# Two-layer network kernel: early loads, a start with three expert banks, a new table of offsets, and no unread products

## The chip, the cores and the metric

The kernel runs on one core of a Trainium2 chip. The metric is device time in microseconds (us) for one execution. The kernel before took 2360.18 us (median of two runs, 2356.75 and 2363.62).

## The reference, cut to what matters

Sixteen sequences of 512 tokens with 128 channels go through two layers. Each layer multiplies a mixer (layer 0: an RWKV-6 recurrence, layer 1: attention with 16 heads) by the silu of a mixture of eight experts, of which each token uses its top two.

```python
xn = _layernorm(x)
s = _L0_attn_ref(xn, ...)        # token shift, five lora mixes, r k v g, decay, wkv6, group norm, Wo
g = _silu(_L0_ffn_ref(xn, ...))  # top 2 of 8: W3[e] @ (silu(W1[e] x) * (W2[e] x)), weighted by softmax
x = x + s * g
xn = _layernorm(x)
s = _L1_attn_ref(xn, ...)        # 16 heads of 8 channels, softmax over all tokens
g = _silu(_L1_ffn_ref(xn, ...))  # sigmoid gates, top 2 of 8, plus one shared expert
x = x + s * g
```

(In the kernel one batch is one sequence, 512 tokens.)

## The kernel before, in words

**Steps.** The work is cut into steps named (batch, layer, kind, ...): 262 of them for each batch on each engine's list. `due_times()` gives each step a due time from a period and some forty constants, `PLAN` sorts them, and `order(engine)` sorts each engine's own list by due time + `LATER[engine][kind]` + `NUDGE[engine][(slot(batch), layer, kind, ...)]`. Each engine then runs its list in that order, first in, first out, waiting on semaphores. So the tables of numbers alone decide what stands behind what. `slot` says which row of the table a batch uses: batches 0 and 1, the middle ones by parity, and batches 14 and 15.

**Layer 0 of a batch.** `load` (SP) brings the sequence in, `norm` and `normx` normalise it (DVE, with a power on POOL), `normT` transposes it on PE, `route` makes the router's scores. When two batches (a duo) are routed, `rank` (PE) and three `place` steps (DVE) compute where each token's row goes; the `index` cast on line 2229 is the last of them. `scatter` then writes 8 pieces for each batch into a DRAM buffer `xs_d`, sorted by expert, with indirect DMAs from POOL; a `rest` (a power on eight columns, `pause_sb`, line 1798) stands ahead of every third piece. `fetch` (SP) reads sorted rows back, `xT` transposes them.

**Expert units.** The 23 blocks of 128 rows of a duo go in pairs: `up`, `gate` (line 1405, 4 products of 128x128 each) and `down` (line 1423). ACT takes tanh of `up` (line 1665), DVE multiplies (line 2001), DVE multiplies by `gate` (line 2009), PE runs `down`, ACT copies it to `y_sb` (line 1672). All three go through one PSUM bank, `bank_x`. Weights come from DRAM by `weights` steps on SP (lines 1299 to 1301) into a ring of four; a load waits for the `down` that used the slot. `yout` writes results to DRAM, `gather` (POOL, indirect) reads them back, `combine` and `finish` end the layer.

**The mixer of layer 0**: `mixin`, five `lora`, `decay`, `proj`, `value`, then `diag`, `pair`, five `level`, `cross...`, `wkvsum`, `wkv`, `wkvT`, `finish`, all through `bank_mix`, with POOL and ACT in between (`decays`). **Layer 1** has `smax` (line 1565, into `bank_s`, emptied by a DVE maximum), `soft` (line 1583, into `bank_st`, emptied by ACT's exp) and `pv` (line 1597).

**Unread products.** The table `IDLE` puts matrix products of a constant (128x256, line 1349) ahead of some steps, 246 in all, nearly all at the program's start. Nothing reads them.

**Loads.** SP issues the first sequence, three small constants, 12 loads for the mixer (`mix_loads`, line 1230), the zero fill of the two `xs_d` buffers (line 1232), the shared expert (line 1234), and only then the second sequence (line 1244).

Of the kernel before, what the change touches and what calls it, by code (L numbers as in the profile page):

```python
# [27 lines left out]
ALU = mybir.AluOpType  # L28
# [3 lines left out]
P = 128  # L32
# [15 lines left out]
DUO = 2  # L48
DT = DUO * NT
# [14 lines left out]
IDLE_WIDE = 256  # L64
# [65 lines left out]
        (0, 0, 'cross128'): 19.377, (0, 0, 'cross256'): 16.553, (0, 0, 'cross512', 0): 20.519, (0, 0, 'cross512', 1): 16.836, (0, 0, 'decay'): -1.814,  # L130
        (0, 0, 'diag'): -6.166, (0, 0, 'down', 0): -27.555, (0, 0, 'down', 1): -8.479, (0, 0, 'down', 2): -14.477, (0, 0, 'down', 3): -5.684,
        (0, 0, 'down', 4): 0.551, (0, 0, 'down', 5): 7.752, (0, 0, 'down', 6): 6.12, (0, 0, 'down', 7): 16.451, (0, 0, 'down', 8): 11.861,
        (0, 0, 'down', 9): 18.641, (0, 0, 'down', 10): 22.426, (0, 0, 'down', 11): 18.945, (0, 0, 'finish'): 11.524, (0, 0, 'gate', 0): -28.814,
        (0, 0, 'gate', 1): -17.551, (0, 0, 'gate', 2): -13.398, (0, 0, 'gate', 3): -3.097, (0, 0, 'gate', 4): 2.107, (0, 0, 'gate', 5): -1.491,
        (0, 0, 'gate', 6): 10.23, (0, 0, 'gate', 7): 15.043, (0, 0, 'gate', 8): 5.44, (0, 0, 'gate', 9): 9.806, (0, 0, 'gate', 10): 24.506,
        (0, 0, 'gate', 11): 20.603, (0, 0, 'level', 0): 1.331, (0, 0, 'level', 1): 10.167, (0, 0, 'level', 2): 8.693, (0, 0, 'level', 3): 20.344,
        (0, 0, 'level', 4): 18.031, (0, 0, 'lora', 0): -2.769, (0, 0, 'lora', 1): -0.835, (0, 0, 'lora', 2): -6.16, (0, 0, 'lora', 3): -5.986,
        (0, 0, 'lora', 4): -2.602, (0, 0, 'mixin'): -7.688, (0, 0, 'normT'): -99.174, (0, 0, 'pair'): -3.896, (0, 0, 'proj', 0): -2.309,
        (0, 0, 'proj', 1): -7.085, (0, 0, 'proj', 3): -8.431, (0, 0, 'rank'): 33.254, (0, 0, 'route'): -26.07, (0, 0, 'up', 0): -29.598,
        (0, 0, 'up', 1): -23.088, (0, 0, 'up', 2): -10.364, (0, 0, 'up', 3): -9.791, (0, 0, 'up', 4): 1.955, (0, 0, 'up', 5): 1.254,  # L140
        (0, 0, 'up', 6): 9.187, (0, 0, 'up', 7): 11.229, (0, 0, 'up', 8): 0.815, (0, 0, 'up', 9): 10.646, (0, 0, 'up', 10): 22.007,
        (0, 0, 'up', 11): 20.74, (0, 0, 'value'): -6.608, (0, 0, 'wkv'): 15.487, (0, 0, 'wkvT'): 13.927, (0, 0, 'wkvsum'): 13.98,
        (0, 0, 'xT', 0): -27.365, (0, 0, 'xT', 1): -36.215, (0, 0, 'xT', 2): -3.705, (0, 0, 'xT', 3): -6.86, (0, 0, 'xT', 4): -7.933,
        (0, 0, 'xT', 5): 9.563, (0, 1, 'attnv'): -0.529, (0, 1, 'down', 1): 31.042, (0, 1, 'down', 2): 2.21, (0, 1, 'down', 3): 1.345,
        (0, 1, 'down', 4): -1.785, (0, 1, 'down', 5): -0.319, (0, 1, 'down', 6): 0.455, (0, 1, 'down', 7): -3.193, (0, 1, 'down', 8): 1.194,
        (0, 1, 'down', 9): 2.261, (0, 1, 'down', 10): 0.572, (0, 1, 'down', 11): -3.404, (0, 1, 'down', 12): -2.122, (0, 1, 'down', 13): -1.434,
        (0, 1, 'finish'): -6.768, (0, 1, 'gate', 0): -2.748, (0, 1, 'gate', 1): 16.653, (0, 1, 'gate', 2): 4.551, (0, 1, 'gate', 3): 0.176,
        (0, 1, 'gate', 4): 2.179, (0, 1, 'gate', 5): 1.487, (0, 1, 'gate', 6): -1.448, (0, 1, 'gate', 7): -0.718, (0, 1, 'gate', 8): 1.279,
        (0, 1, 'gate', 9): 3.162, (0, 1, 'gate', 10): -0.36, (0, 1, 'gate', 11): -0.997, (0, 1, 'gate', 12): -0.178, (0, 1, 'gate', 13): -1.601,
        (0, 1, 'headsT', 0): -8.494, (0, 1, 'headsT', 1): -4.87, (0, 1, 'headsT', 2): -3.355, (0, 1, 'headsT', 3): 2.427, (0, 1, 'mrow', 0): -2.626,  # L150
        (0, 1, 'mrow', 1): -2.488, (0, 1, 'mrow', 2): 3.957, (0, 1, 'mrow', 3): 0.105, (0, 1, 'normT'): 3.935, (0, 1, 'outT'): -2.108,
        (0, 1, 'pv', 0, 0): 5.997, (0, 1, 'pv', 0, 1): -8.301, (0, 1, 'pv', 1, 0): 7.474, (0, 1, 'pv', 1, 1): -7.126, (0, 1, 'pv', 2, 0): 4.108,
        (0, 1, 'pv', 2, 1): -4.19, (0, 1, 'pv', 3, 0): 7.793, (0, 1, 'pv', 3, 1): 0.065, (0, 1, 'qk', 5): 5.384, (0, 1, 'qk', 6): 15.345,
        (0, 1, 'rank'): 7.59, (0, 1, 'route'): 13.099, (0, 1, 'smax', 0, 0, 0): 12.413, (0, 1, 'smax', 0, 0, 1): 15.538,
        (0, 1, 'smax', 0, 1, 0): 10.972, (0, 1, 'smax', 0, 1, 1): 13.583, (0, 1, 'smax', 0, 2, 0): 5.163, (0, 1, 'smax', 0, 2, 1): 4.703,
        (0, 1, 'smax', 0, 3, 0): 2.343, (0, 1, 'smax', 0, 3, 1): 1.032, (0, 1, 'smax', 1, 0, 0): -5.868, (0, 1, 'smax', 1, 0, 1): -4.679,
        (0, 1, 'smax', 1, 1, 0): -5.943, (0, 1, 'smax', 1, 1, 1): -4.918, (0, 1, 'smax', 1, 2, 0): -6.1, (0, 1, 'smax', 1, 2, 1): -0.891,
# [2126 lines left out]
```

## Time and profile before

| what | value |
|---|---|
| median of the runs | 2360.18 us |
| the profiled execution's own time | 2358.59 us |
| its span, first to last instruction | 2356.8 us |
| mean granted TensorE clock | 0.965 of full speed |
| busy share PE / DVE / ACT / POOL | 92% / 66% / 49% / 53% |
| DMA | 248.24 MB, mean 105 GB/s |

Busy time of an engine is the time in which it has an instruction under way; idle time is put down to what ended it. SPq is the queue of SyncE, which issues most DMAs. "PEclk" is the share of full TensorE clock that the chip granted: 1.00 is 2.4 GHz, 0.50 is 1.2 GHz.

### The profile page before, as it was taken

The numbers are of one execution on the slowest core, as the hardware profiler recorded it, in microseconds if no ns is written. First come the engines' busy times: TensorE is split into PE (matmuls) and PEld (weight loads), VectorE is DVE, ScalarE is ACT, GpSimd is POOL, SyncE is SP. The second block draws the span as 40 slices with busy tenths as digits, with TensorE's granted clock in tenths as the row PEclk, the third lists the DMA queues.
The fourth block names the chain that finished last, engine by engine and source line by source line (L and its number), as shares of the span: only waits on it lengthen the run. The fifth ranks groups of instructions, "written<-read, shape, count | busy, mean of one in ns | idle before, by whom it ended". The sixth has DMA issues, their size and how long they took to land.

```text
span 2356.8 us, 49918 instructions
## 1 busy us (share of the span) xinstructions
PE 2176.1 (92%) x17094; PEld 1413.0 (60%) x17094; DVE 1548.9 (66%) x3351; ACT 1161.3 (49%) x1877; POOL 1248.6 (53%) x1364
## 2 busy tenths in 40 slices
PE   9998899999999999999999999999999999998884
PEld 7764566666565666566565656666665656564462
DVE  2137576777868586777767696867768685766441
ACT  0132345555555556555555556555555555563352
POOL 2246517455754756555744765565745676335303
PEclk9999889999999999999999999999999999997796
DMA  3330123433344333534343333424343344321241
GB/s 112 104 117 17 61 84 108 126 105 119 119 118 120 109 119 98 151 91 129 99 136 116 112 124 110 136 88 120 110 133 104 116 129 115 113 64 37 62 142 39
DMA packets 308759, 248.24 MB, mean 105 GB/s; under 512 B 31040, under 2 KB 300064, under 8 KB 308512
## 3 DMA queue, kind: packets, MB, share of 16 engines
q1 hardware_dynamic: 292128, 211.46, 30.0%
q0 software_dynamic: 16384, 33.59, 4.9%
q8 instruction: 143, 2.34, 0.4%
q14 instruction: 104, 0.85, 0.1%
HBM read 195.77 MB, written 48.10 MB: 103 GB/s over the span
## 4 chain that ended last, share of the span: by engine, by line
PE 53%; DVE 11%; issue 5%; ACT 4%; POOL 4%; DMA 2%; SPq 2%; ACTq 0%; POOLq 0%; DVEq 0%
PE bank_x L1405 10%; PE bank_pv L1597 7%; PE bank_x L1423 5%; PE bank_mix L1475 5%; PE bank_s L1565 3%; PE bank_st L1583 3%; DVE rowmax L2119 2%; PE bank_x L1396 2%; POOL yg L1880 2%; DMA xs_sb<-xs_d 1%; PE bank_mix L1434 1%; DVE hid L2001 1%; DVE hid L2009 1%; PE bank_x L1417 1%; PE bank_attn L1604 1%
## 5 line engine op out<-in xcount | busy, mean ns | idle before, releaser
L2119 DVE TENSOR_REDUCE rowmax<-bank_s 128x2 f32<-128x1024 f32 x508 | 620.0, 1220 | 185.3 <-PE bank_s L1565 183.2
L1736 ACT ACTIVATE probs<-bank_st 128x1024 f32<-128x1024 f32 x508 | 519.1, 1022 | 294.8 <-PE bank_st L1583 291.7
L1405 PE MATMUL bank_x<-xT_sb,wbuf 128*128 128x128 f32 x2944 | 423.0, 286 | 20.4 <-DVE hid L2001 11.1
L1405 PEld LDWEIGHTS bank_x<-xT_sb,wbuf 128*128 128x128 f32 x2944 | 368.9, 193 | 111.6 <-issue 42.2
L1880 POOL DMA_INDIRECT yg<-ys_d,index x256 | 252.5, 986 | 296.4 <-issue 176.6
L2001 DVE SCALAR_TENSOR_TENSOR hid<-hid,bank_x 128x512 f32<-128x512 f32 x224 | 149.2, 666 | 247.2 <-ACT hid L1665 245.7
L1565 PE MATMUL bank_s<-ks,qs 32*128 32x512 f32 x1016 | 257.0, 501 | 17.4 <-DVE rowmax L2119 16.6
L1583 PE MATMUL bank_st<-qs,ks 32*128 32x512 f32 x1016 | 257.8, 503 | 5.4 <-ACT probs L1736 5.1
L1597 PE MATMUL bank_pv<-probs,v 128*32 128x512 f32 x2048 | 255.4, 618 | 5.9 <-ACT probs L1736 5.9
L2009 DVE TENSOR_TENSOR hid<-hid,bank_x 128x512 f32<-128x512 f32 x224 | 148.9, 665 | 131.4 <-PE bank_x L1405 103.3
L1423 PE MATMUL bank_x<-wbuf,hid 128*128 128x128 f32 x1472 | 213.1, 288 | 11.5 <-DVE hid L2009 11.0
L1423 PEld LDWEIGHTS bank_x<-wbuf,hid 128*128 128x128 f32 x1472 | 183.9, 195 | 63.4 <-DVE hid L2009 42.1
L1798 POOL TENSOR_TENSOR pause_sb<-ones_sb,power_sb 128x8 f32<-128x8 f32 x128 | 215.6, 1685 | 4.5
L1665 ACT ACTIVATE hid<-bank_x 128x512 f32<-128x512 f32 x224 | 130.3, 582 | 140.2 <-PE bank_x L1405 112.8
L1819 POOL TENSOR_TENSOR xmixT<-moved,xnT 128x512 f32<-128x512 f32 x80 | 87.8, 1098 | 192.7 <-DVE moved L2039 186.5
L1868 POOL DMA_INDIRECT xs_d<-xn,index x128 | 128.2, 1002 | 107.7 <-DVE index L2229 80.9
L1565 PEld LDWEIGHTS bank_s<-ks,qs 32*128 32x128 f32 x1016 | 95.7, 184 | 120.3 <-issue 49.1
L1583 PEld LDWEIGHTS bank_st<-qs,ks 32*128 32x128 f32 x1016 | 95.6, 184 | 98.4 <-issue 53.2
L1868 POOL DMA_INDIRECT xs_d<-xgate,index x128 | 132.6, 1036 | 33.9 <-POOL xgate L1862 26.4
L1672 ACT ACTIVATE y_sb<-bank_x 128x256 f32<-128x256 f32 x192 | 72.0, 375 | 138.7 <-PE bank_x L1423 137.4
L1597 PEld LDWEIGHTS bank_pv<-probs,v 128*32 128x32 f32 x2048 | 55.9, 112 | 114.9 <-issue 108.7
L1349 PE MATMUL bank_pv<-ones_sb 128*128 128x256 f32 x460 | 112.4, 391 | 0.0
(247 smaller groups left out, 3560.4 us busy)
## 6 DMA issues: line engine op xcount, KB each, us to landing
wbuf<-up SPq DMA_DIRECT2D x368, 128.0 KB
wbuf<-gate SPq DMA_DIRECT2D x368, 128.0 KB
wbuf<-down SPq DMA_DIRECT2D x368, 128.0 KB
xs_sb<-xs_d SPq DMA_DIRECT2D x80, 256.0 KB, 3.1
ys_d<-y_sb SPq DMA_DIRECT2D x80, 256.0 KB
xn<-x SPq DMA_DIRECT2D x16, 256.0 KB, 3.4
x<-x SPq DMA_DIRECT2D x16, 256.0 KB, 3.2
yg<-ys_d,index POOLq DMA_INDIRECT x256
```

The costliest lines, as they stand in the source:

```text
L1405: last = mm(ps[:, (FT * i + f) * P:(FT * i + f + 1) * P], wbuf[:, load % WRING, part, f * P:(f + 1) * P], rows, start=True, stop=True)
L1423: last = mm(bank[XB][:, i * P:(i + 1) * P], hid[:, NUMBER[n, layer, "up", u] % HRING, (FT * i + f) * P:(FT * i + f + 1) * P], wbuf[:, load ...
L1565: last = mm(ps[:, i * T:(i + 1) * T], qs[rows, slot, q * P:(q + 1) * P], ks[rows, slot, :], start=True, stop=True)
L1583: last = mm(ps[:, i * T:(i + 1) * T], ks[rows, slot, k * P:(k + 1) * P], qs[rows, slot, :], start=True, stop=True)
L1597: last = mm(ps[32 * j:32 * j + 32, :], v1_all[:, k, (DK + 1) * (HG * g + j):(DK + 1) * (HG * g + j) + VCOLS], probs[:, pair_slot(n, g, k, ...
L1736: A(probs[:, pair_slot(n, g, k, pair)].rearrange("p i c -> p (i c)"), content(s, b)[:], ACT.Exp).then_inc(emptied[b], 1)
L1798: tt(pause_sb[:], ones_sb[:].to_broadcast([P, 8]), power_sb[:], ALU.pow).then_inc(rested, 1)
L1868: pool.indirect_dma_start(xs_d[layer][:, :], where, src, None).then_inc(scattered0 if layer == 0 else scattered1[piece % GRING], 16)
L1880: pool.indirect_dma_start(yg[layer][:, k, q, :], None, ys_d[layer][:, :], where).then_inc(gathered[layer], 16)
L2001: v.scalar_tensor_tensor(out=hid[:, i % HRING, 0:wide], in0=hid[:, i % HRING, 0:wide], scalar=1.0, in1=bank[XB][:, 0:wide], op0=ALU.add, o ...
L2009: v.tensor_tensor(hid[:, i % HRING, 0:wide], hid[:, i % HRING, 0:wide], ps[:, 0:wide], ALU.mult).then_inc(emptied[XB], 1)
L2119: v.reduce_max(peaks[:, PAIR * pair:PAIR * pair + PAIR, q], ps, AX).then_inc(emptied[b], 1)
```

## The change

What computes the output is the same set of steps. Changed are:

1. **Loads.** The second sequence is loaded right behind the three small constants. The 12 `mix_loads` are issued by ACT, ahead of its first step, and no longer by SP.
2. **Rests.** The 16 scatter pieces of layer 0 of the first duo have no `rest` between them.
3. **Banks.** In layer 0 of the first duo (`n == 0 and layer == 0`), `up` goes to `bank_x`, `gate` to `bank_s`, `down` to `bank_st`. Elsewhere all three stay in `bank_x`.
4. **Offsets.** All entries of `NUDGE` are new, for the middle batches too. The first four and the last four batches have rows of their own (`ENDS = 4`); the table has ten slots where it had six.
5. **Unread products.** The table `IDLE` and the code that issued it are gone. The five products of the start (`WARM_START`) and the one ahead of each layer 1 `normT` stay.

```diff
+ENDS = 2 * DUO
-IDLE_WIDE = 256
 NUDGE = {
     "pe": {
-        (0, 0, 'decay'): -1.814, (0, 0, 'mixin'): -7.688, (0, 0, 'normT'): -99.174, (0, 0, 'rank'): 33.254,
+        (0, 0, 'decay'): -25.34448, (0, 0, 'mixin'): -102.78224, (0, 0, 'normT'): -300.89953, (0, 0, 'rank'): -127.26345,
...
-IDLE = {
-    (0, 0, 'normT'): 18, (0, 0, 'route'): 1, (1, 0, 'normT'): 36, (1, 0, 'route'): 1, (0, 0, 'rank'): 3, (0, 0, 'xT', 0): 92,
...
-}
 def slot(n):
-    return n if n < DUO else n - (B - DUO) + 2 * DUO if n >= B - DUO else DUO + n % DUO
+    return n if n < ENDS else n - (B - ENDS) + ENDS + DUO if n >= B - ENDS else ENDS + n % DUO
+def unit_bank(n, layer, kind):
+    if n == 0 and layer == 0:
+        return {"up": XB, "gate": SB, "down": TB}[kind]
+    return XB
...
         if kind in ("up", "gate", "down"):
-            return [XB]
+            return [unit_bank(n, layer, kind)]
...
             for dst, src in loads:
                 sp.dma_start(dst, src).then_inc(s_load, 16)
+            sp.dma_start(xn[0][1][:], x[1].rearrange("(q p) c -> p q c", p=P)).then_inc(x_in[1], 16)
             sp.wait_ge(s_set, NSET)
-            for dst, src in mix_loads:
-                sp.dma_start(dst, src).then_inc(s_mix, 16)
...
-                    if n > 0:
+                    if n >= 2:
                         sp.dma_start(xn[0][n % 2][:], x[n].rearrange("(q p) c -> p q c", p=P)).then_inc(x_in[n % 2], 16)
...
-                if s in IDLE:
-                    idle(s, IDLE[s])
...
             act.wait_ge(s_set, NSET)
+            for dst, src in mix_loads:
+                act.dma_start(dst, src).then_inc(s_mix, 16)
             for s in order("act"):
...
-                    rest(which[0])
+                    if first > 0 or layer > 0:
+                        rest(which[0])
                     pool.indirect_dma_start(xs_d[layer][:, :], where, src, None).then_inc(...)
```

(All waits on `filled[XB]` and `emptied[XB]` for expert units now ask `unit_bank` for the bank.)

**PE, from the ranks of the first duo to its first units**, before. `both` and `tri_sb` make the ranks, `xs_sb` are sorted rows, `wbuf` the experts' weights:

```order
L1381 MATMUL bank_mix<-both,tri_sb 128x64
L1382 MATMUL bank_mix<-both,ones_sb 128x64
L1349 MATMUL bank_pv<-ones_sb 128x256 x92
L1390 MATMUL bank_mix<-ident_sb,xs_sb 128x128 x4
L1349 MATMUL bank_pv<-ones_sb 128x256
L1405 MATMUL bank_x<-xT_sb,wbuf 128x128 x4
L1349 MATMUL bank_pv<-ones_sb 128x256 x3
L1405 MATMUL bank_x<-xT_sb,wbuf 128x128 x4
L1349 MATMUL bank_pv<-ones_sb 128x256
L1423 MATMUL bank_x<-wbuf,hid 128x128 x4
```

and of the change, in the same place (the two rank products stand right ahead of the first row):

```order
L1890 MATMUL bank_mix<-xxxT,mix_sb 128x512
L1891 MATMUL bank_mix<-xxxT,mix_sb 128x512
L1895 MATMUL bank_mix<-mixa,mix_sb 128x512 x3
L1899 MATMUL bank_mix<-xmixT,dec_sb 128x512
L1901 MATMUL bank_mix<-elwc,dec_sb 128x512
L1850 MATMUL bank_mix<-ident_sb,xs_sb 128x128 x4
L1865 MATMUL bank_x<-xT_sb,wbuf 128x128 x4
L1905 MATMUL bank_mix<-xmixT,sq 128x512
L1865 MATMUL bank_s<-xT_sb,wbuf 128x128 x4
L1895 MATMUL bank_mix<-mixa,mix_sb 128x512
L1884 MATMUL bank_st<-wbuf,hid 128x128 x4
```

The unread products are gone. The mixer's `mixin`, three `lora` and `decay` of batch 0 moved ahead of the first `xT`; in the kernel before, `mixin` stands behind the fourth `up`.

**POOL, the scatter of the first duo**, before (`xn_0` and `xn_1` are the normalised batches, `shiftT` and `xmixT` belong to the mixer):

```order
L1868 DMA xs_d<-xn_0,index_0 2944x128 x3
L1798 TENSOR_TENSOR pause_sb<-ones_sb,power_sb 128x8
L1868 DMA xs_d<-xn_0,index_0 2944x128 x3
L1798 TENSOR_TENSOR pause_sb<-ones_sb,power_sb 128x8
L1868 DMA xs_d<-xn_0,index_0 2944x128 x2
L1868 DMA xs_d<-xn_1,index_0 2944x128 x2
L1811 TENSOR_TENSOR shiftT<-xnT_0 128x512
L1868 DMA xs_d<-xn_1,index_0 2944x128
L1798 TENSOR_TENSOR pause_sb<-ones_sb,power_sb 128x8
L1868 DMA xs_d<-xn_1,index_0 2944x128 x3
L1798 TENSOR_TENSOR pause_sb<-ones_sb,power_sb 128x8
L1868 DMA xs_d<-xn_1,index_0 2944x128 x2
```

and of the change:

```order
L2276 TENSOR_TENSOR shiftT<-xnT_0 128x512
L2334 DMA xs_d<-xn_0,index_0 2944x128 x8
L2334 DMA xs_d<-xn_1,index_0 2944x128 x5
L2284 TENSOR_TENSOR xmixT<-moved,xnT_0 128x512
L2334 DMA xs_d<-xn_1,index_0 2944x128 x3
```

The four pauses are gone, the token shift moved ahead of the pieces, and one mixer sum moved in between them.

## Rows read from the trace of the kernel before

**Rows 1.** The page: busy time of each engine and its share of the span.
```profile
PE 2176.1 (92%) x17094; PEld 1413.0 (60%) x17094; DVE 1548.9 (66%) x3351; ACT 1161.3 (49%) x1877; POOL 1248.6 (53%) x1364
```

**Rows 2.** Windows, PE alone: stretch, us, busy (instructions), granted clock, DMA, GB/s.
```profile
83.00:166.00 83.00, 74.63 (x621) 1.00 0.42 129
190.00:240.00 50.00, 42.89 (x169) 0.86 0.07 19
240.00:280.00 40.00, 35.54 (x351) 1.00 0.20 62
280.00:305.00 25.00, 22.57 (x104) 0.56 0.20 61
420.00:2100.00 1680.00, 1591.01 (x13267) 0.99 0.39 115
2135.00:2225.00 90.00, 72.49 (x277) 0.64 0.16 48
```

**Rows 3.** The same view of line 1349 alone, the unread products.
```profile
83.00:166.00 83.00, 12.63 (x46) 1.00 0.42 129
190.00:240.00 50.00, 9.23 (x26) 0.86 0.07 19
240.00:280.00 40.00, 7.32 (x28) 1.00 0.20 62
310.00:420.00 110.00, 0.00 (x0) 1.00 0.35 109
```

**Rows 4.** Timeline of the start: start, us, engine, line, what [idle before <-releaser].
```profile
5.59 0.33 SPq L1230 DMA_DIRECT2D cols_sb<-cols  x1
11.44 4.06 SPq L1232 DMA_DIRECT2D xs_d<-kT  x2
16.55 1.28 ACT L1643 ACT_TABLE_LOAD   x1 [16.55 <-PE bank_mix L1339]
21.37 0.19 DVE L2160 TENSOR_TENSOR both<-pick 128x32 f32<-128x32 f32 x1
22.58 0.46 SPq L1244 DMA_DIRECT2D xn<-x  x1
28.26 0.87 DVE L1956 BATCH_NORM_STATS2 stats<-xn 128x6 f32<-128x128 f32 x4 [6.70 <-DMA xn<-x]
36.90 0.60 PE L1339 MATMUL bank_mix<-ident_sb,xn 128*128 128x128 f32 x4
44.98 0.17 DVE L2229 CAST index<-spotf 128x16 uint32<-128x16 f32 x1
45.46 1.18 POOL L1868 DMA_INDIRECT xs_d<-xn,index  x1 [14.76 <-DVE index L2229]
49.22 1.67 POOL L1798 TENSOR_TENSOR pause_sb<-ones_sb,power_sb 128x8 f32<-128x8 f32 x1
72.30 0.97 POOL L1868 DMA_INDIRECT xs_d<-xn,index  x1 [0.30 <-issue]
74.56 0.94 SPq L1284 DMA_DIRECT2D xs_sb<-xs_d  x2
81.93 0.60 PE L1390 MATMUL bank_mix<-ident_sb,xs_sb 128*128 128x128 f32 x4
```

**Rows 5.** The page: DMA issues, size of one, median us from issue to landing.
```profile
xs_sb<-xs_d SPq DMA_DIRECT2D x80, 256.0 KB, 3.1
```

**Rows 6.** Timeline: mixer products between units, the last unit's end, the second mixer's start.
```profile
106.56 1.10 PE L1434 MATMUL bank_mix<-mixa,mix_sb 128*128 128x512 f32 x2
165.05 0.68 PE L1423 MATMUL bank_x<-wbuf,hid 128*128 128x128 f32 x4 [0.17 <-DVE hid L2009]
189.56 1.10 PE L1429 MATMUL bank_mix<-xxxT,mix_sb 128*128 128x512 f32 x2 [1.37 <-DVE expd L2104]
```

**Rows 7.** Waits of PE in 420 to 2100 us: total, times, longest.
```profile
PE bank_x L1423 <- DVE hid L2009: 6.6, 17, 2.4
PE bank_x L1396 <- DVE hid L2001: 5.3, 13, 0.7
```

More of the change, by code:

```diff
@@ L129 @@
     "pe": {
[L130 to L133, printed above, removed]
@@ L138 @@
[L138 to L141, printed above, removed]
@@ L142 @@
[L142 to L145, printed above, removed]
@@ new lines @@
+        (5, 0, 'lora', 4): -1.79049, (5, 0, 'mixin'): 0.57636, (5, 0, 'normT'): -1.31859, (5, 0, 'pair'): 7.29346, (5, 0, 'proj', 0): -5.58977,
+        (5, 0, 'proj', 1): -3.16659, (5, 0, 'proj', 3): 6.40935, (5, 0, 'route'): -1.02642, (5, 0, 'value'): 1.10491, (5, 0, 'wkv'): -0.22531,
+        (5, 0, 'wkvT'): -2.04352, (5, 0, 'wkvsum'): -0.48607, (5, 1, 'attnv'): 1.3277, (5, 1, 'down', 1): -1.77389, (5, 1, 'finish'): 4.42126,
+        (5, 1, 'gate', 0): 4.80065, (5, 1, 'gate', 1): 0.55902, (5, 1, 'headsT', 0): 2.89095, (5, 1, 'headsT', 1): -3.6966,
@@ new lines @@
+        (9, 0, 'lora', 2): -4.06792, (9, 0, 'lora', 3): -2.27123, (9, 0, 'lora', 4): -8.80176, (9, 0, 'mixin'): 1.61646, (9, 0, 'normT'): -2.39759,
+        (9, 0, 'pair'): 4.04172, (9, 0, 'proj', 0): -5.82423, (9, 0, 'proj', 1): -1.6904, (9, 0, 'proj', 3): -3.89261, (9, 0, 'route'): -1.71731,
+        (9, 0, 'value'): -6.87939, (9, 0, 'wkv'): -0.74351, (9, 0, 'wkvT'): 3.65044, (9, 0, 'wkvsum'): 2.90494, (9, 1, 'attnv'): 4.87328,
+        (9, 1, 'down', 1): 32.9175, (9, 1, 'finish'): 128.22296, (9, 1, 'gate', 0): 0.84293, (9, 1, 'gate', 1): 22.00307,
@@ L389 @@
-        (1, 0, 'level', 4): 7.485, (1, 0, 'lora', 0): -9.023, (1, 0, 'lora', 1): -0.882, (1, 0, 'lora', 2): -1.226, (1, 0, 'lora', 3): 2.216,
-        (1, 0, 'lora', 4): -3.437, (1, 0, 'mixin'): -12.747, (1, 0, 'norm'): -15.076, (1, 0, 'normx'): -8.5, (1, 0, 'pair'): -0.478,
-        (1, 0, 'proj', 0): 9.915, (1, 0, 'proj', 3): -3.327, (1, 0, 'route'): 18.485, (1, 0, 'weigh'): 76.15, (1, 0, 'wkv'): -5.918,
-        (1, 0, 'wkvT'): -2.635, (1, 0, 'yn'): -2.342, (1, 1, 'combine'): -1.91, (1, 1, 'finish'): 7.812, (1, 1, 'gate', 0): 7.842,
@@ new lines @@
+        (5, 0, 'lora', 3): 2.51285, (5, 0, 'lora', 4): -4.59611, (5, 0, 'mixin'): -9.35538, (5, 0, 'norm'): -14.46708, (5, 0, 'normx'): -4.70684,
+        (5, 0, 'pair'): 2.89663, (5, 0, 'proj', 0): 1.61144, (5, 0, 'proj', 3): 2.27142, (5, 0, 'route'): -3.29271, (5, 0, 'weigh'): 58.47602,
+        (5, 0, 'wkv'): -6.90956, (5, 0, 'wkvT'): -5.28071, (5, 0, 'yn'): -4.49175, (5, 1, 'combine'): 1.86394, (5, 1, 'finish'): 6.81544,
+        (5, 1, 'gate', 0): 0.19535, (5, 1, 'gate', 1): -1.56435, (5, 1, 'headsT', 0): -2.70492, (5, 1, 'headsT', 1): -7.97417,
```

1602 lines of the change are left out of this document (1009 added, 593 removed), and 180 rows, old and new, of the table NUDGE.

## Prediction

> **What bounds the kernel now.** I read the page first: PE is busy 92% of the span, no other engine over 66% [rows 1]. Then the windows by stretch, since a mean hides the ends. From 420 to 2100 us PE is busy 1591.0 of 1680 us at a clock of 0.99, that is 94.7% [rows 2]: the middle is bound by PE, and all the idle time in it is 89 us. The ends are different. Until 81.93 us PE does almost nothing that is read: the first sorted rows are only transposed then [rows 4]. Near the end, from 2135 to 2225 us, it is busy 72.5 of 90 us, at a clock of 0.64 [rows 2]. So I follow the start along the timeline, and ask of the rest only whether the new order or a lower clock takes something away.
>
> **Start, part 1: until the first sorted rows.** In the kernel before, three things delay the index. The second sequence is issued only at 22.58 us, behind the zero fill. Its transposes stand behind 36 unread products and run at 36.90. From there to the end of the index cast, 45.15, it is 8.25 us [rows 4].
>
> After the change the second sequence is issued fifth, ahead of all that is issued from 5.59 us on. What is late now is ACT: it issues 12 loads first. SP needed from 5.59 to 11.44 us for them [rows 4]; I give ACT the same. From ACT's table load to the end of the first batch's `both` it is 21.56 - 16.55 = 5.0 us, so `both` is there at 16.4, and the second batch's transposes can start about 2 us earlier, at 14.7, when the scores are copied. With 8.25 us, and 2 us more because PE's short products may run at the half clock, the index is there at 25 us. The scatter also waits for the zero fill, which was issued at 11.44 and now starts 6 us earlier, but shares the DMA engines with ACT's loads; I put the first piece at 26 us (bounds 23 and 32). It was 45.46: 19.5 us gained.
>
> The scatter lasted from 45.46 to 73.27, 27.8 us. Each of four pauses costs 1.67 us and about 0.19 of issue, 7.4 us together; the token shift moves ahead, one mixer sum comes in, about 1.1 us each. A piece without a pause costs 0.97 + 0.30 us [rows 4]. So 16 pieces and the sum: 16 x 1.27 + 1.4 = 21.7, ending at 47.7 us. The fetch was issued 1.3 us after the last piece [rows 4], and lands in 3.1 us [rows 5]. Before, it would have been there at 78.1, but PE was still at the 92 unread products until 81.93: 3.8 us that go too. So the first `xT` runs at about 47.7 + 1.3 + 3.4 = 52.4 us, 29.5 us earlier (bounds 50 and 59). What of the mixer now stands ahead of it on PE needs the sum on POOL behind the thirteenth piece, at 43 us; then two products, two ACT steps and the DVE scan follow, some 8 us. That is just hidden; if it is not, `xT` waits for it.
>
> **Start, part 2: the units.** From 83 to 166 us PE was busy 74.6 us, of which 12.6 were unread products [rows 2, 3]; 62 us are read by someone. The change takes `mixin`, three `lora` and `decay` out of this stretch (seven products of 128x512, a pair of which has a row of 1.10 us [rows 6] and each product two such instructions: 7.4 us) and brings `cross512`, `wkvsum` and `wkv` in, 5.9 us by their counts at that pace: 60.5 us. That is the lower bound; the upper one is the old length, 83 us, as the chain on POOL and ACT is unchanged. Three banks take away the wait of `gate` for DVE to empty `up`, but not the next limit: a weights load waits for the `down` of two units ago. I take 73 us, the middle of the two bounds, with nothing in the rows to favour either.
>
> Against this stands the clock. From 280 to 305 us the old kernel ran at 0.56 although PE was busy 22.57 of 25 us [rows 2], after the stretch from 166 on in which it waited for the layer's tail. That stretch did the work of some 12.6 us at full clock, 10 us lost. A cold start of the units at 52 us is likely too; with part of the idle time before the units absorbing it, I charge 6 us. So this stretch is 79 us long, against 82.4 before: the last `down` ends at 53.5 + 79 = 132.5.
>
> The Trainium skill, TensorE: Matmul & The Clock Gate, Part 1, says that an idle PE falls to 1.2 GHz and gets 2.4 GHz back after sustained work. That speaks against dropping the unread products. The trace agrees only in part: in the row from 280 to 305 PE worked almost without a gap and still had the half clock. Where the clock came back at once, as by the page's rule with dense units, the sum below would be 11 us lower.
>
> **Start, part 3: the tail of the first layer.** From the end of the last `down` (165.73) to the second batch's `mixin` (189.56) it was 23.8 us [rows 6], through the store, eight gathers with two pauses, `combine` and `finish`. The power for the group norm (on eight columns, as a pause, so 1.67 us [rows 4]) now stands ahead of the gathers, so 22.1 remain, and `mixin` runs at 154.6 us, 35 us earlier. This mark carries through: behind it both PE lists hold the same steps.
>
> **Behind the start.** From 190 to 280 us the old kernel spent 16.5 us on unread products [rows 3], mostly in gaps, with the clock at 0.86 and 1.00 [rows 2]. Without them PE enters this stretch cold after 20 idle us. Read work there is 33.7 + 28.2 = 61.9 us; if ten of them run at half clock and half of that is not in a gap, it costs 5 us. Nothing if the chip grants the clock soon; 25 if it stays away.
>
> **Middle.** The new offsets shift PE's steps by two places on average; kinds and counts are the same. The waits that a better order of units could save are those of PE on `bank_x`: 6.6 + 5.3 = 11.9 us in 1680 [rows 7]. In the new PE list the pairs of unit steps with little other work between them are somewhat fewer, so I take a third of the waits: -4 us. Bounds: -15 (all of them and a little of the others in the 89 idle us) and, as any of the DVE and ACT lists may be worse, +10.
>
> **End.** The chain from batch 15's layer 0 through 16 scatter pieces, each with its pauses as before, is the same. 0 us; bounds -6 and +6, three of the pauses each way.
>
> **Sum.** 2358.6 (the profiled execution's own time, 1.6 under the median) - 35 + 5 - 4 = 2324.6; I say 2325.
>
> **Rivals.**
> 1. *Full cover*: the clock returns at once and the units run at PE's bound. Then they take 62 us, `mixin` runs at 53.5 + 62 + 22.1 = 137.6, 52 us earlier; middle and ends give another 10. 2358.6 - 62 = 2297 us. For it: the clock stayed at 1.00 from 310 us on without one unread product [rows 3]. Against: the stretch at 280.
> 2. *Late loads*: ACT's issues or the zero fill hold the first scatter until 32 us or later. 6 to 10 more: 2333. For it: the second sequence, queued behind the zero fill at 22.58, was read at 28.26 only, 5 us behind the end of its issue [rows 4]. The Trainium skill, Trainium Kernel Development and Optimization, Key Constraints, says that loads from SP and ACT use the same 16 DMA engines, so that a second issuer saves issue time only. No run here shows ACT issuing loads.
> 3. *Cold start, slower than before*: the unread products were what held the clock. If it stays at 1.2 GHz, the 60.5 us of the units become 121, the last `down` ends at 174.5, `mixin` runs at 197, 7 later than before; the 61.9 us behind it cost 15 to 25 more: 2358.6 + 7 + 20 = 2386. It decides from some 35 us of read work run at the half clock, which eats the gain. For it: 0.64 from 2135 us [rows 2]. Against: there PE waited for other engines, while in the new start mixer products stand in each gap of a unit.
> 4. *The change does little*: part 1's gain is lost because POOL and ACT, not PE, pace the mixer until `wkvsum`. The units then take 83 us, with the clock's price hidden in them: 4 us more than the sum, and as much as 10 with a late mixer: 2335. I count it with the second rival.
>
> **How the numbers follow.** The sum 0.46 (own range 2308 to 2340), full cover 0.28, late loads or little gain 0.16, cold 0.10. Range 2294 to 2348: below it a tenth, full cover with a middle that gains 15; above it most of the cold case. A measurement can tell 2% (47 us) from no change: faster by that much means below 2313. That takes in most of full cover and a sixth of the sum: 0.35. Slower by it needs the cold case and a worse middle: 0.04.
>
> **What the new profile would show.** The first indirect scatter near 26 us and the first transpose of `xs_sb` near 52; the last `down` of layer 0 near 132; the second `mixin` near 155; a granted clock below 1.00 until about 70 us and again behind 135; in the middle PE busy near 95% and waits on `bank_x` near 8 us. I am wrong if the mark at 155 is off by more than 10 us, if the middle's length for the same steps moves by more than 10, or if the last 200 us do.

## The result and the profile after

The changed kernel took 2275.14 us (median of two runs, 2273.75 and 2276.52) against 2360.18 us before: ratio 0.965, 95% interval 0.9617 to 0.9683. It is 85 us faster, where 35 us were forecast (2325 us, range 2294 to 2348, so it ended 19 us below the range). The profiled execution took 2276.52 us, its span is 2274.4 us, the mean clock 0.947.

The page, busy time of the engines after, answering to [rows 1]:

```profile
PE 2066.5 (91%) x16602; PEld 1326.1 (58%) x16602; DVE 1555.4 (68%) x3351; ACT 1155.1 (51%) x1877; POOL 1240.2 (55%) x1360
```

The work is the same but for 492 matrix instructions of unread products, so the way through it can be cut at the same steps. Each mark but the end of the last `down` is the start of a row of the timeline (batch n's first `mixin` product, the first scatter piece, and so on); the last column is after less before.

| from ... to | before, us | after, us | difference |
|---|---|---|---|
| start to first scatter piece | 45.5 | 33.2 | -12.3 |
| to first transpose of sorted rows | 36.5 | 25.4 | -11.1 |
| to end of the last `down` of layer 0 | 83.8 | 75.4 | -8.4 |
| to second mixer (batch 1) | 23.8 | 22.3 | -1.5 |
| to third mixer (batch 2) | 135.6 | 142.9 | +7.4 |
| to batch 4's mixer | 260.0 | 256.9 | -3.1 |
| to batch 14's mixer ("the middle") | 1307.9 | 1275.4 | -32.5 |
| to the last duo's layer 1 scatter (first piece) | 275.0 | 270.1 | -4.9 |
| to the last duo's first gather in layer 1 | 146.2 | 131.5 | -14.7 |
| to the last gather | 33.1 | 31.8 | -1.3 |

So the start gave 33.3 us by the second mixer (forecast: 35), the stretch behind it took 7.4 back (forecast: 5), and then 56 us came from parts for which the forecast had 4. The table adds up to 82 us, the difference of the two profiled executions.

The start of the changed kernel, timeline rows as in [rows 4] and [rows 6]:

```profile
2.73 0.43 SPq L1700 DMA_DIRECT2D xn<-x  x1
5.40 0.39 ACTq L2249 DMA_DIRECT2D cols_sb<-cols  x1
...
12.69 5.87 ACTq L2249 DMA_DIRECT2D mix_sb<-mix  x5
...
18.59 1.28 ACT L2104 ACT_TABLE_LOAD   x1 [18.59 <-issue]
...
32.69 0.17 DVE L2697 CAST index<-spotf 128x16 uint32<-128x16 f32 x1
...
33.17 1.18 POOL L2334 DMA_INDIRECT xs_d<-xn,index  x1 [11.57 <-DVE index L2697]
```

ACT issued its 12 loads from 5.40 to 18.56, 13.2 us, where SP had needed 5.85 [rows 4], and its table load waited for that alone ("issue"). The index came at 32.86.

Windows of PE, answering to [rows 2]: first before, cut at the table's marks,

```profile
189.60:325.10 135.50, 121.24 (x783) 0.86 0.16 50
585.10:1893.00 1307.90, 1240.39 (x10363) 0.99 0.39 116
2168.00:2314.00 146.00, 120.89 (x693) 0.84 0.32 95
```

then after: the wait for the first sorted rows, the units' stretch, the tail of the first layer, and the same work as above:

```profile
35.00:58.00 23.00, 13.70 (x14) 0.50 0.34 111
58.00:130.00 72.00, 63.18 (x621) 0.93 0.50 150
133.90:156.20 22.30, 2.28 (x13) 0.55 0.12 32
156.20:299.10 142.90, 126.37 (x721) 0.69 0.14 43
556.10:1831.50 1275.40, 1220.96 (x10363) 1.00 0.40 119
2102.00:2233.00 131.00, 109.64 (x674) 0.88 0.36 106
```

Time at half clock in a window is 2 x (1 - clock) x length, as the granted clock has only the two levels 1.2 and 2.4 GHz here: 38 us before and 89 after from the second to the third mixer, 47 and 31 in the last pair. In the middle, idle time of PE fell from 67.5 to 54.4 us and busy time from 1240.4 to 1221.0, with the same 10,363 instructions. Where the clock fell in the old middle, finer windows show (PE, kernel before):

```profile
750.00:765.00 15.00, 13.30 (x71) 0.89 0.23 69
810.00:830.00 20.00, 18.85 (x146) 0.83 0.43 126
1280.00:1290.00 10.00, 8.29 (x34) 0.83 0.30 85
1540.00:1555.00 15.00, 13.06 (x57) 0.77 0.40 121
```

By the same formula these are 3.3 + 6.8 + 3.4 + 6.9 = 20 us at half clock; the new middle has none.

### The profile page after: what moved, and what is told of

It is laid out like the page before. It is cut to its first block and busy times, and to the rows that moved or that the text cites. A ratio compares the mean times of both kernels' runs of the same rounds, so it can differ in the third digit from the quotient of the medians.

```text
span 2274.4 us, 48930 instructions
## 1 busy us (share of the span) xinstructions
PE 2066.5 (91%) x16602; PEld 1326.1 (58%) x16602; DVE 1555.4 (68%) x3351; ACT 1155.1 (51%) x1877; POOL 1240.2 (55%) x1360
## 5 line engine op out<-in xcount | busy, mean ns | idle before, releaser
L1865 PE MATMUL bank_x<-xT_sb,wbuf 128*128 128x128 f32 x2852 | 413.4, 288 | 15.0 <-DVE hid L2468 6.6
L1865 PEld LDWEIGHTS bank_x<-xT_sb,wbuf 128*128 128x128 f32 x2852 | 358.6, 194 | 115.3 <-issue 51.8
L2263 POOL TENSOR_TENSOR pause_sb<-ones_sb,power_sb 128x8 f32<-128x8 f32 x124 | 208.2, 1679 | 4.1
L1884 PE MATMUL bank_x<-wbuf,hid 128*128 128x128 f32 x1380 | 197.8, 286 | 6.4 <-DVE hid L2477 5.3
L2477 DVE TENSOR_TENSOR hid<-hid,bank_x 128x512 f32<-128x512 f32 x212 | 140.8, 664 | 82.8 <-PE bank_x L1865 63.5
L1884 PEld LDWEIGHTS bank_x<-wbuf,hid 128*128 128x128 f32 x1380 | 170.1, 193 | 43.9 <-DVE hid L2477 30.4
L2537 DVE COPY_PREDICATED xxxT<-masks_sb,bank_mix 128x512 f32<-128x512 int32 x96 | 70.3, 732 | 40.9 <-PE bank_mix L1936 39.1
```

What stands on the lines that cost most here:

```text
L1865: last = mm(ps[:, (FT * i + f) * P:(FT * i + f + 1) * P], wbuf[:, load % WRING, part, f * P:(f + 1) * P], rows, start=True, stop=True)
L1884: last = mm(ps[:, i * P:(i + 1) * P], hid[:, NUMBER[n, layer, "up", u] % HRING, (FT * i + f) * P:(FT * i + f + 1) * P], wbuf[:, load % WRI ...
L2263: tt(pause_sb[:], ones_sb[:].to_broadcast([P, 8]), power_sb[:], ALU.pow).then_inc(rested, 1)
L2477: v.tensor_tensor(hid[:, i % HRING, 0:wide], hid[:, i % HRING, 0:wide], ps[:, 0:wide], ALU.mult).then_inc(emptied[b], 1)
```

## Experiments

In what follows "the middle" is from batch 4's to batch 14's mixer, and e1 to e4, e5 to e8, e9 to e12 and e13 to e16 each shared a chip and the runs of the kernel before.

### The lists of the middle and of the end (e1 to e4)

Both tables make lists of the same steps (`by` sorts the plan by one table, `WORKS` says which kinds an engine does). Cut where both lists of an engine hold the same steps so far, they can be joined. e2 is the changed kernel with the old lists between two cuts, e3 the kernel before with the new ones there, e4 the changed kernel with the old lists behind the second cut.

```diff
+OTHER = {...}    # the other kernel's NUDGE
+CUTS = {"sp": (139, 578), "pe": (548, 2349), "act": (357, 1545), "pool": (181, 691), "dve": (343, 1422)}
 def order(engine):
...
+    lists = by(NUDGE, slot), by(OTHER, other_slot)
+    mine = [[s for s in steps if s[2] in WORKS[engine]] for steps in lists]
+    cuts = 0, *CUTS[engine], len(mine[0])
+    done = [s for i, (lo, hi) in enumerate(zip(cuts, cuts[1:])) for s in mine[i % 2][lo:hi]]
...
```

> The changed kernel once more, as the yardstick on this chip: 2275 us, 85 less than the kernel before. Marks as in its first profile: second mixer at 156, that of batch 4 at 556, that of batch 14 at 1831, last gather at 2265.

Measured: 2269.69 us, ratio 0.9609 (0.956 to 0.9659). The middle took 1279.2 us.

> The changed kernel, but from about batch 4's mixer to batch 14's each engine follows the old list (1801 of 2864 PE steps); start and end as changed. Theory A (the new order of the middle saves the 32 us by which 585 to 1893 shrank to 556 to 1831): about 2275 + 30 = 2305 us, the middle 1305 to 1308 us long. Rival B (the middle gained because the clock never fell in it, which comes from the start, not from the order): the old profile has about 20 us at half clock in the middle, so at most 10 us of the 32 are clock; the rest would stay, and the kernel is at 2275 to 2280.

Measured: 2301.17 us, ratio 0.9749 (0.9697 to 0.98), 31.5 us more than e1.

> The kernel before, but from about batch 4's mixer to batch 14's each engine follows the new list; start (with unread products, pauses, late loads) and end as before. Theory A: 2360 - 30 = 2330 us, the middle 1275 to 1280 us long. Rival B: 2350 to 2360 us, as the start that it blames is the old one.

Measured: 2323.88 us, ratio 0.9839 (0.9785 to 0.9893), 36.9 us less than the kernel before. The middle as a window of PE, e2 first, then e3:

```profile
560.90:1860.80 1299.90, 1232.71 (x10362) 1.00 0.39 117
```

```profile
585.20:1868.70 1283.50, 1228.67 (x10364) 0.99 0.40 118
```

With before and after this makes a table of two by two:

| the middle: us, PE idle, PE busy | clock fell (17 to 20 us at half) | clock held (0 to 3 us at half) |
|---|---|---|
| old lists | before: 1307.9, 67.5, 1240.4 | e2: 1299.9, 67.2, 1232.7 |
| new lists | e3: 1283.5, 54.8, 1228.7 | after: 1275.4, 54.4, 1221.0 |

The lists are worth 24.4 and 24.5 us, whichever clock: 12 to 13 of idle time, and 11.7 of time that the profile counts as busy. The clock is worth 8 us, all of it busy time: 17 us more at half clock went with it in both rows. Two more profiles lie between: e1 (new lists, 10 us at half clock) took 1279.2 us, e6 below (old lists, 10 us) 1304.4. So theory A holds and rival B names the smaller part.

Half of the 11.7 us has a plain source. The score products of attention (`smax` into `bank_s`, `soft` into `bank_st`) use 32 of the array's 128 rows each, and a pair of either kind can run at the same time as one of the other. The windows of PE with these products alone (tile `ks`, which both read), before and after:

```profile
585.10:1893.00 1307.90, 180.60 (x1280) 0.99 0.39 116
```

```profile
556.10:1831.50 1275.40, 174.36 (x1280) 1.00 0.40 119
```

Each kind by itself keeps PE busy for 159.8 to 160.2 us in all four profiles, but together they cover 180.6 and 180.4 us with the old lists (before, e2) and 174.7 and 174.4 with the new ones (e3, after). The new lists put `smax` and `soft` side by side more often, which is 6 us. Where the other 6 us of busy time went no view shows; waits too short to count as idle are one possibility.

Which waits went is seen in PE's waits, 585 to 1893 us before,

```profile
PE bank_mix L1381 <- DVE moved L2039: 5.7, 5, 1.3
...
PE bank_attn L1390 <- DMA xs_sb<-xs_d: 4.4, 6, 1.2
...
PE bank_pv L1597 <- ACT probs L1736: 3.3, 5, 0.7
```

and in the same work after:

```profile
PE bank_mix L1841 <- DVE moved L2507: 1.9, 5, 0.4
...
PE bank_attn L1850 <- DMA xs_sb<-xs_d: 1.0, 1, 1.0
```

The ranks no longer stand right behind a lora product whose bank DVE has yet to empty, the sorted rows are there in time, and `pv` is no longer in the list of waits: these three alone went down by 10.5 us. The waits on `bank_x`, by which the prediction priced the middle, add up to 11.5 us in the first list and 9.2 in the second.

> The changed kernel, but from about batch 14's mixer on each engine follows the old list. Theory C (the own offsets of the last batches give the 19 us by which the way from batch 14's mixer to the last instruction shrank): 2275 + 19 = 2294 us. Rival D (the end is the same chain and it gained because the clock happened to be lower in the old profile, 0.64 against 0.8): 2275 to 2280 us.

Measured: 2283.08 us, ratio 0.9683 (0.9635 to 0.9731), 13.4 us more than e1. The window from the last duo's scatter to its first gather is 140.5 us long, against 131.5 in e1. Theory C is the nearer, at two thirds of its size.

The rest of theory C's 19 us is mostly the unread products, which e4 leaves out as the changed kernel does. The table `IDLE` had 17 of its 246 products in the last duo's layer 1. In the kernel before, from the last duo's first scatter piece in layer 1 to the last gather (line 1349, PE):

```profile
2168.00:2347.30 179.30, 9.82 (x30) 0.82 0.29 84
```

From the last duo's first layer 1 scatter piece to the last gather the profiles, e5 and e6 below among them, make another two by two:

| last layer 1 scatter to last gather, us | with unread products | without |
|---|---|---|
| old lists | before: 179.3, e3: 179.6 | e4: 173.5, e6: 173.7 |
| new lists | e5: 169.1 | after: 163.3, e1: 163.2, eleven others: 161.7 to 166.3 |

The lists are worth 10 us there and the unread products 6, in either row or column. The stretch ahead of it, from batch 14's mixer, took 265.8 to 275.1 us with the new lists and 269.1 to 276.1 with the old ones: most of its 4.9 us in the first table is the spread of single executions.

What the lists moved is seen in the rows; which of it gave the 10 us is not. SP's and POOL's timeline of the kernel before, at its last layer 1 scatter (the gap ahead of batch 15's first piece, the last piece; then the fetch):

```profile
2191.37 0.39 POOL L1862 TENSOR_TENSOR xgate<-xn,wtmp 128x128 f32<-128x128 f32 x1 [6.13 <-issue]
...
2207.52 1.01 POOL L1868 DMA_INDIRECT xs_d<-xgate,index  x1 [0.28 <-POOL xgate L1862]
```

```profile
2211.25 0.34 SPq L1299 DMA_DIRECT2D wbuf<-up  x1
...
2214.70 0.42 SPq L1265 DMA_DIRECT2D out<-x  x1
2215.32 0.98 SPq L1284 DMA_DIRECT2D xs_sb<-xs_d  x2
```

After:

```profile
2135.32 1.01 POOL L2334 DMA_INDIRECT xs_d<-xgate,index  x1 [0.28 <-POOL xgate L2327]
```

```profile
2137.76 0.95 SPq L1755 DMA_DIRECT2D xs_sb<-xs_d  x2
2139.71 0.35 SPq L1770 DMA_DIRECT2D wbuf<-up  x1
```

In the old SP list the fetch of the last sorted rows stood behind six weights loads and a store of the output, and was issued 7.8 us after the last piece; in the new one it stands ahead of them, 2.4 us after it. And the 6.13 us gap of POOL between two pieces is gone: from the first to the last of the 16 pieces it is 33.7 instead of 39.5 us. e4 has both again:

```profile
2119.55 0.39 POOL L2843 TENSOR_TENSOR xgate<-xn,wtmp 128x128 f32<-128x128 f32 x1 [6.19 <-issue]
```

```profile
2143.53 0.98 SPq L2271 DMA_DIRECT2D xs_sb<-xs_d  x2
```

The profile puts POOL's gap down to "issue", but the kernel has a wait there: batch 15's first piece is multiplied by the gate weights `wtmp`, which DVE makes. In DVE's timeline, before and after:

```profile
2191.02 0.20 DVE L2179 RECIPROCAL wtmp<-wtmp 128x8 f32<-128x8 f32 x1
```

```profile
2115.34 0.20 DVE L2647 RECIPROCAL wtmp<-wtmp 128x8 f32<-128x8 f32 x1
```

Before, the weights were there at 2191.22, 0.15 us ahead of the piece that waited for them; after, they were there 1.6 us before POOL came to that piece. But neither the gap nor the late fetch is what PE waited for. PE before, at the first of these sorted rows:

```profile
2220.49 3.78 PE L1417 MATMUL bank_x<-shared_sb,hid 128*128 128x128 f32 x16
...
2224.92 0.73 PE L1349 MATMUL bank_attn<-ones_sb 128*128 128x256 f32 x2
2225.50 0.60 PE L1390 MATMUL bank_attn<-ident_sb,xs_sb 128*128 128x128 f32 x4
```

The rows fetched at 2215.32 landed 4.0 us later, at 2219.3, and PE turned to them only at 2225.50, without a gap: its own list held other steps ahead of them. In e2 the fetch was issued 4.4 us after the last piece instead of 2.4, and the transpose still came 9.9 us after that piece, as in the changed kernel (18.0 before). So PE's own list is the likelier place of the gain; no run changes it alone.

### One change of the start at a time (e5 to e8, e12)

e5 puts `IDLE` and its code back into the changed kernel; e6 empties it in the kernel before (`IDLE = {}`).

> The changed kernel with the table of unread products of the kernel before put back, all 246. Theory E (half clock at the start costs little, because the stretches in which it falls are paced by waits, and the products stand in the way): the first sorted rows later by up to 4 us (92 products of 0.22 us stand ahead of them), the second mixer at 156 to 165, the stretch from there to the third mixer 135 to 143 as without them, with under 50 us at half clock instead of 84 to 100; in all 2270 to 2285, no gain. Rival F (the clock's return is worth what it is in the middle, where about 20 us at half clock went with 8 us of time): 60 to 110 us less at half clock give 20 us or more back, 2250 us.

Measured: 2345.75 us, ratio 0.9937 (0.9913 to 0.9962), some 70 us more than the changed kernel. Both theories fall. PE's timeline of e5:

```profile
22.67 17.97 PE L1836 MATMUL bank_pv<-ones_sb 128*128 128x256 f32 x72
...
72.25 41.41 PE L1836 MATMUL bank_pv<-ones_sb 128*128 128x256 f32 x184
```

A product is two instructions of 0.225 us, so the 92 take 41.4 us; the expectation took one for the product and was half of it. They had filled a wait, and now start only at 72.25 behind `decay`, which has moved ahead of them. The 36 in the first row stand ahead of the second sequence's transposes, and the first scatter comes at 49.0 instead of 33.2. Together they put the first transpose of sorted rows at 113.5 instead of 58.5. The size of the filler fits one order only.

> The kernel before without its unread products, nothing else. Theory E: the second sequence's transposes run at 32 instead of 36.9 and the first sorted rows are transposed when they land, so the start gains 5 + 4 us and gives at most that back to the clock: 2350 to 2362 us. Rival F: the clock falls for about 100 us as in the changed kernel and this costs 20 us or more: 2375 us or slower.

Measured: 2368.39 us, ratio 1.0036 (1.0004 to 1.0067): 1 to 16 us slower. In its profile (of the fastest of its ten runs) the first transpose comes 9.5 us earlier, as expected, but the units take 90.6 instead of 83.8 us, the tail 27.6 instead of 23.8, and the stretch to the third mixer 147 instead of 135.6: 12.5 us lost by batch 2's mixer. At the other end, behind the last layer 1 scatter, 5.6 us are gained. Alone, part 5 of the change costs a little more than it frees; theory E was right in the first part and too low in the second. That stretch, PE, in e6:

```profile
190.60:337.60 147.00, 123.05 (x727) 0.70 0.15 46
```

> The changed kernel with up and gate of the first duo's units in bank_x and only down in bank_st. Theory G (own banks let PE run gate without waiting for DVE and ACT to empty up): gate stands 1 to 2 us later in each of 12 units where little lies between, the stretch from the first transpose of sorted rows to the last down grows from 75 to 80 us or more, total 2275 to 2282. Rival H (PE and the mixer's chain fill this stretch, the banks don't matter): 75 to 76 us, total unchanged.

```diff
-        return {"up": XB, "gate": SB, "down": TB}[kind]
+        return {"up": XB, "gate": XB, "down": TB}[kind]
```

Measured: 2295.71 us, ratio 0.972 (0.9662 to 0.9778), 21 to 26 us above the medians of the changed kernel. The units took 98.8 us instead of 75 to 77. Theory G holds on the mechanism, with four times its smallest growth; its total, 2275 to 2282, was too low. PE's waits from 55 to 160 us in e7:

```profile
PE bank_x L1865 <- DVE hid L2468: 12.4, 10, 1.9
```

The changed kernel has no such wait in its list for this stretch. That is half of the 23 us. The other half is busy time, 80.1 us against 66.2, at half clock for 41 us against 9. That the ten waits of 1.2 us took the clock away is argued from this one profile, not shown. `down` kept its own bank here, so what that bank is worth no run tells.

> The changed kernel with the mixer's 12 loads back on SP, but behind the zero fill. Theory I (ACT's 12 issues, 13.2 us long, hold its table load until 18.6 and with it the index): the first sequence's transposed rows are copied at 10 to 12 instead of 19.9, the index is there near 25 instead of 32.9, the first scatter near 26 if the zero fill is there, the second mixer at 148 to 151, total 2267 us or 7 less than the changed kernel. Rival J (the scatter waits for the zero fill anyway, or the loads on SP come late for the mixer): the first scatter stays near 32, total unchanged.

```diff
             for dst, src in zero_loads:
                 sp.dma_start(dst, src).then_inc(s_zero, 16)
+            for dst, src in mix_loads:
+                sp.dma_start(dst, src).then_inc(s_mix, 16)
...
-            for dst, src in mix_loads:
-                act.dma_start(dst, src).then_inc(s_mix, 16)
```

Measured: 2265.24 us, ratio 0.9617 (0.9576 to 0.9657). Timeline of e8:

```profile
9.12 5.25 SPq L1705 DMA_DIRECT2D cols_sb<-cols  x1
9.83 1.28 ACT L2106 ACT_TABLE_LOAD   x1 [9.83 <-PE bank_mix L1812]
...
18.64 2.28 SPq L1705 DMA_DIRECT2D mix_sb<-mix  x5
...
20.97 0.42 SPq L1707 DMA_DIRECT2D shared_sb<-up  x1
...
23.75 1.17 POOL L2334 DMA_INDIRECT xs_d<-xn,index  x1 [10.91 <-DVE index L2697]
```

The table load starts 8.8 us earlier, the first scatter 9.4, and it doesn't wait for the zero fill. Theory I holds on the mechanism; the units give 2 to 3 us back. The 12 loads are hardly issued faster here: from 9.12 to 20.92 on SP, 11.8 us, against 13.2 on ACT. What helps is that ACT's table load no longer stands behind them. On SP the time goes into the first load behind the zero fill (5.25 us); the five `mix` loads take 2.28, where on ACT, beside the zero fill and the shared expert's loads, they took 5.87. Ahead of the zero fill all 12 took 5.85 us [rows 4]. So the issue is slow beside and behind the zero fill on either engine; whether ACT is slower by itself no run tells.

> The changed kernel with the pauses between the first duo's scatter pieces. Four of 1.67 us and 0.19 of issue: the scatter 7.4 us longer, the first xT 5 to 7 us later (the mixer's products ahead of it hide 2 at most), total 2275 to 2281. Rival N (the units and the mixer are held by the mixer's chain on POOL, which the pauses delay as well): all of it and more, 2280 or above.

```diff
-                    if first > 0 or layer > 0:
-                        rest(which[0])
+                    rest(which[0])
```

Measured: 2278.07 us, ratio 0.9667 (0.9646 to 0.9689). From the first piece to the first transpose it is 32.0 instead of 25.4 us: the pauses cost 6.6, as expected, and the stretches behind are as long as they were (76.3 and 22.3 us to the second mixer).

### Which engines' lists (e9, e10)

As e2, but the old lists in the middle on some engines only (the two cuts of the others are made equal).

> As e2 (the changed kernel with the old lists from batch 4's to batch 14's mixer), but only for PE, ACT and DVE; SP and POOL follow the new lists throughout. Theory K (the 24.5 us of the middle lie in what PE, ACT and DVE do in which order): as e2, the middle about 1300 us long, total near 2301. Rival L (they lie in SP's loads and POOL's pieces, which come earlier in the new lists): the middle near 1276, total near 2272.

Measured: 2382.32 us, ratio 1.0096 (1.0062 to 1.013). The middle as a window of PE, and its costliest wait:

```profile
561.30:1963.10 1401.80, 1290.47 (x10364) 0.95 0.36 108
```

```profile
PE bank_s L2542 <- ACT ks L2702: 28.2, 5, 5.9
```

> The complement of e9: only SP and POOL follow the old lists in the middle. Theory K: the middle near 1276 us, total near 2272. Rival L: near 1300 us, total near 2301. If both lists are needed, both kernels stand between.

Measured: 2314.17 us, ratio 0.9829 (0.9792 to 0.9867). The same two views:

```profile
545.10:1857.90 1312.80, 1232.63 (x10363) 0.99 0.39 116
```

```profile
PE bank_attn L2366 <- DMA xs_sb<-xs_d: 11.6, 7, 6.0
```

Theories K and L both fall, and so does "between". The old compute lists with the new SP and POOL lists need 1401.8 us, more than any other; the new compute lists with the old SP and POOL lists 1312.8, more than all old lists together (1299.9 to 1307.9). The gain belongs to neither group of engines: the lists fit each other. Part of e9's length is the clock, 150 us at half against 20 and less in the others, and its profile is of the slowest of its four runs, 15 us above their median; its idle time alone, 111.5 us, is 44 above that of all old lists.

### Half clock behind the start, and a better version (e11, e13 to e16)

e11 is e8 with those unread products alone that lie from the first batch's `wkvT` to batch 2's first `xT` (50 of the 246):

```diff
+IDLE = {
+    (0, 0, 'wkvT'): 9, (0, 0, 'finish'): 3, (1, 0, 'mixin'): 10,
+    ...
+    (0, 1, 'smax', 1, 1, 1): 4, (0, 1, 'smax', 1, 2, 0): 5, (0, 1, 'mrow', 1): 2, (0, 1, 'smax', 2, 0, 1): 2, (2, 0, 'xT', 0): 1,
+}
```

> e8 (the mixer's loads on SP behind the zero fill) and 50 of the old unread products, only those from the tail of the first batch's layer 0 (ahead of wkvT, finish and the second mixer) to batch 2's first xT. Theory M (half clock in that stretch costs time where PE is full, and products that lie in waits avoid it): from the second to the third mixer 129 to 131 us with about 40 us at half clock, against 134 to 147 with 84 to 111; total 2258 to 2262. Rival E (half clock there is hidden): 134 us or more, total 2265 to 2270.

Measured: 2257.93 us, ratio 0.958 (0.9556 to 0.9604). From the second to the third mixer, PE, in e11 and then in e1:

```profile
147.60:278.60 131.00, 118.29 (x777) 0.87 0.15 46
```

```profile
158.30:291.90 133.60, 119.41 (x721) 0.73 0.15 46
```

Four kernels then ran on one chip with five rounds each. e13 is the changed kernel, e14 is e8, e15 is e11, and e16 has 16 more unread products in the waits of the first mixer and 24 instead of 10 ahead of the second.

> The changed kernel as the yardstick on this chip: ratio to the kernel before 0.961 to 0.965, about 2272 us.

> e8 again with more rounds. Theory I: 9.7 us saved ahead of the first scatter, 2 given back in the units, so 7 to 8 less than the changed kernel, ratio about 0.960. Rival J (what is gained ahead is lost to half clock behind): as the changed kernel.

> e11 again with more rounds, beside the two others. Theory M: 4 to 10 us less than e14, ratio 0.955 to 0.958. Rival E: as e14.

> As e15, with 16 unread products also in the waits of the first batch's mixer ahead of the first sorted rows (mixin 5, lora 1 each, decay 5, first xT 3), and 24 instead of 10 ahead of the second mixer. Theory M: the units' first 17 us at half clock become few, their stretch 2 to 4 us shorter, total 3 us less than e15. Rival E: the products delay the mixer's chain as much as they save, total as e15 or up to 5 more.

| | median us | ratio, 95% interval | second to third mixer, us (at half clock) |
|---|---|---|---|
| e13, the changed kernel | 2273.83 | 0.9624, 0.9600 to 0.9647 | 128.5 (54) |
| e14, mixer's loads on SP | 2265.17 | 0.9582, 0.9560 to 0.9604 | 135.6 (75) |
| e15, and 50 unread products | 2260.87 | 0.9573, 0.9549 to 0.9597 | 131.2 (34) |
| e16, and more of them | 2259.80 | 0.9578, 0.9553 to 0.9603 | 131.8 (34) |

e14 is 8.7 us below e13, as theory I said, although the intervals still touch (of e13's five runs only the lowest, 2265.38, lies below any of e14's); e15 and e16 can't be told from e14. Theory M is neither shown nor refuted by the times. In the eleven profiles with the new lists and without unread products in that stretch its length goes with the clock: 128.5 us with 54 at half clock (e13), 131.5 with 61 (e10), 133.2 to 137.5 with 73 to 75 (e1, e4, e7, e8, e9, e12, e14), 142.9 with 89 (after), 146.6 with 99 (e2). The same kernel gave e13, e1 and after, so that stretch alone moves the time by 14 us from one execution to the next. That the clock is the cause of the length, and not the reverse, is argued from these, not shown. The version to prefer is e14, with the loads back on SP behind the zero fill: far below the kernel before, and by its median below the changed one.

## Why the prediction was wrong, step by step

**The step that failed is the middle.** "I take a third of the waits: -4 us. Bounds: -15 ... and ... +10": it was -32.5, of which 24.5 are the lists (before against e3, e2 against after) and 8 the clock. Three errors are in it. The gain was looked for in the waits on `bank_x`, 11.9 us [rows 7], of which little went; it lay in many small waits elsewhere. The bound was set at those waits, although the same part had named 89 idle us. And even the idle time is no bound: 12 of the 24.5 us were inside what the profile counts as busy, half of that because score products ran side by side more often. That steps move by two places on average was taken for little; with the lists of some engines alone moved, the middle took 37 (e10) and 126 us (e9) longer than with all of them. The clock in the middle was not in the sum at all, since 0.99 looked like full; 20 us at half clock hide in it. That it held in the measured execution is luck: in e1, the same kernel, it fell for 10 us.

**The end failed too.** "The chain from batch 15's layer 0 ... is the same. 0 us; bounds -6 and +6": it was -20.9 from batch 14's mixer on. Of it 10 us are the lists, 6 the unread products (e4, e5 and e6 against the others), and 5 lie within what single executions differ by. The pieces and pauses are indeed the same, but the chain was taken to be them alone: the way from the last piece to PE's first transpose fell from 18.0 to 9.9 us, and by PE's own list more likely than by the fetch. And part 5 of the change was priced at the start only, although 17 of the products stood in the last duo. By its own signs the prediction was wrong in two of three: the middle moved by more than 10 us, and so did the last 200; the mark at 155 held.

**Start, part 1.** "I give ACT the same" was wrong: 13.2 us, not 5.85. With that the first scatter came at 33.17, outside the bounds of 23 and 32, and not at 26; e8 puts it at 23.75. The rival of late loads had this mechanism and its place, at 6 to 10 us, and e14 measured 8.7. The scatter itself was right, 21.3 us for 21.7: the pauses cost 6.6 us (e12) where 7.4 were counted. The first transpose stood at 58.5 instead of 52.4.

**Start, part 2.** The units took 75.4 us; 73 and 6 for the clock were forecast, 79. That the clock would be low there was right, but only the beginning, some 9 us, was at half. The three banks got no price of their own; that `gate` doesn't share one with `up` is worth 22 to 23 us (e7). **Part 3** was right, 22.3 us for 22.1. The mark of the second mixer, 156.25 for 154.6, was met because the late index (the first transpose 6.1 us late) and the faster units (3.6 us less) largely cancel, which is luck.

**Behind the start** +7.4 was measured and +5 forecast; the runs with the same lists show it between -7 and +11, so size and sign of the term are luck of the execution, and go with the clock. **The cold rival** did not come: the clock was at half for 89 of the 142.9 us, but the stretch took only 7.4 us more. PE was busy 126.4 us in it, against 121.2 before, of which 16.5 had been unread products [rows 3]. **Full cover**, 2297 us, was nearest in the total and wrong in its reason: its 52 us at the second mixer were 33.

In the tail of the first layer PE was busy 2.3 of 22.3 us and the clock was at half for 20 of them; in the window from 35 to 58 us it was at 0.50 throughout, with PE busy 13.7 of 23 us. The rule of the Trainium skill, TensorE: Matmul & The Clock Gate, Part 1, is that an idle PE falls to 1.2 GHz. The tail agrees with it. Keeping PE busy with products that nobody reads was worth 1 to 16 us in the old kernel (e6) and nothing that can be told apart in the new one (e15 against e14).

## What to carry to other kernels

When a change replaces the order of a part that repeats, price it by everything PE doesn't do at full pace there, idle and stretched busy time, and not by the one wait that the change seems to be about; 2.5% of a long middle weighed as much as the whole start (32.5 and 33.3 us). Before a late transfer is blamed, compare its landing with the time at which its reader gets to it: the last fetch was issued 5 us earlier after the change, but PE had not waited for it before. And filler sized for a wait has to be sized again, or dropped, with every change of the order around it.

## What the runs showed of the hardware beside

Twelve loads took 13.2 us to issue on ACT with SP issuing the zero fill and the shared expert's loads at the same time, with the table load behind them held for all of it; 11.8 us on SP behind the zero fill (e8); and 5.85 us on SP ahead of it [rows 4]. Two kinds of products that use 32 rows of the array each kept PE busy for 160 us by themselves and for 174 to 181 together. In a kernel whose PE is busy 95% the clock may or may not fall for some 10 to 20 us in 1300; both happened to the same lists (0 in after, 10 in e1), and 17 us more at half clock went with 8 us of time. Two executions of one kernel differed by 14 us in a single stretch of 130 us, the longer one having 35 us more at half clock.
